# Second norm: the variance of one centred tile from ScalarE's accumulator instead of VectorE's statistics

## The diff under test

The tile n = 9 (SQUARES), the second of the second norm, gets no statistics from VectorE. ScalarE squares its four blocks of the bank into a scratch tile (tf) and adds each row up with the activation's accumulator, straight into the place of the variance. The root of this tile takes 1/128 of the sum through its scale. The rest of the pipeline is as it was; the counts for the waits on VectorE's statistics skip this tile.

```diff
+SQUARES = NG + 1
+def var_count(n):
+    return n + (n < SQUARES)
...
             def ln_stats(n):
+                if n == SQUARES:
+                    return
                 dve.wait_ge(ln_in, n + 1)
...
-                dve.wait_ge(ln_st, TPG * (n + 1))
+                dve.wait_ge(ln_st, TPG * var_count(n))
...
             def ln_root(n, which):
-                act.wait_ge(ln_var, n + 1)
+                if n == SQUARES:
+                    act.wait_ge(sq_sums, 1)
+                else:
+                    act.wait_ge(ln_var, var_count(n))
...
                 nc.scalar.activation(ln_sd[:, n % 4, :], ln_mv[:, n % 4, :, 1], ACT.Sqrt,
-                                     bias=consts[:, which:which + 1]).then_inc(ln_sqrt, 1)
+                                     bias=consts[:, which:which + 1],
+                                     scale=1.0 / P if n == SQUARES else 1.0).then_inc(ln_sqrt, 1)
+
+            def ln_squares(n):
+                act.wait_ge(ln_in, n + 1)
+                for j in range(TPG):
+                    last = nc.scalar.activation(tf[:, 0, j * P:(j + 1) * P], bank[n % 4][:, j * P:(j + 1) * P], ACT.Square,
+                                                accum_out=ln_mv[:, n % 4, j, 1:2])
+                last.then_inc(sq_sums, 1)
...
             for n in range(IN_PARTS):
                 normalise(n)
             ln_root(NG, 1)
+            ln_squares(SQUARES)
             for n in range(NG):
                 if n + IN_PARTS < NG - BN_POOL:
                     normalise(n + IN_PARTS)
```

More of the change, by code:

```diff
@@ L258, in build @@
         padded = sem("padded")
+        sq_sums = sem("sq_sums")
         ln_in, ln_st, ln_var, ln_sqrt, ln_rec, ln_xd, ln_xa, ln_back, ln_out = (
```

## What the kernel has to compute

```python
x = x + conv_bn_relu(_ln_c(x))       # deformable 3x3 convolution, batch norm over all pixels, ReLU
t = _to_tokens(x)                    # 4 images x 1024 pixels, 128 channels
t = t + ffn(_ln_t(t))                # 8 experts, mixed by a softmax of the mean token

def _ln_t(v, eps=1e-05):
    m = jnp.mean(v, axis=-1, keepdims=True)
    s = jnp.var(v, axis=-1, keepdims=True)
    return (v - m) / jnp.sqrt(s + eps)
```

## Where the time went without the edit

| | |
|---|---|
| time, median of 3 runs | 436.17 us (434.81 to 436.40) |
| the profiled execution | 434.88 us |
| its span in the profile | 433.1 us |
| TensorE busy | 419.0 us (97%) |
| VectorE busy | 313.2 us (72%) |
| GpSimd busy | 278.9 us (64%) |
| ScalarE busy | 262.0 us (60%) |
| share of the chain of waits on TensorE | 88% |

### One profiled run, no edit

How to read it: one execution, slowest core, us unless ns; L and a number is a source line. 1 busy time by engine, 2 the same in 40 slices (tenths; PEclk the granted TensorE clock), 3 DMA queues, 4 the chain that set the end, 5 groups by cost and what they waited for, 6 DMA issues and landing times.

```text
span 433.1 us, 7955 instructions
## 1 busy us (share of the span) xinstructions
PE 419.0 (97%) x2862; PEld 367.4 (85%) x2862; DVE 313.2 (72%) x635; ACT 262.0 (60%) x482; POOL 278.9 (64%) x177
## 2 busy tenths in 40 slices
PE   5999999999999999999999999788999999999996
PEld 5774999999999999999999999556888888888884
DVE  3783887879879687797777656976766766666665
ACT  2374667776666676665866545966555555555552
POOL 3553777988768857787576606754566666666663
PEclk9999999999999999999999999999999999999999
DMA  7800000000000000000000032000000000000001
GB/s 236 237 2 2 1 2 2 1 2 2 0 2 2 2 1 2 2 2 0 2 0 2 2 107 90 1 2 0 2 24 0 26 24 0 24 24 0 24 1 48
DMA packets 8229, 9.74 MB, mean 22 GB/s; under 512 B 1516, under 2 KB 5612, under 8 KB 8196
## 3 DMA queue, kind: packets, MB, share of 16 engines
q1 hardware_dynamic: 8196, 9.29, 6.7%
HBM read 7.19 MB, written 2.10 MB: 21 GB/s over the span
## 4 chain that ended last, share of the span: by engine, by line
PE 88%; DVE 3%; POOL 2%; ACT 2%; issue 1%; DMA 1%; SPq 1%; POOLq 0%; DVEq 0%
PE bank L639 23%; PE bank L616 14%; PE bank L477 14%; PE bank L479 14%; PE bank L478 14%; PE bank L521 4%; PE bank L494 1%; PE bank L504 1%; DMA xs<-in_x 1%; PE bank L564 1%; POOL xs L448 1%; PE bank L799 1%; POOL conv L436 1%; DVE xh L901 0%; PE bank L777 0%
## 5 line engine op out<-in xcount | busy, mean ns | idle before, releaser
L295 POOL TENSOR_TENSOR s_p<-hat 128x2048 f32<-128x2048 f32 x36 | 131.6, 3656 | 62.4 <-PE bank L616 55.1
L463 POOL TENSOR_TENSOR h2l<-h2f,h2h 128x512 fp32r<-128x512 f32 x63 | 81.9, 1300 | 57.9 <-ACT h2h L1380 57.8
L1027 DVE TENSOR_TENSOR s_ql<-bank,s_qh 128x512 fp32r<-128x512 f32 x144 | 97.7, 688 | 23.9 <-ACT s_qh L1330 23.7
L1330 ACT CAST s_qh<-bank 128x512 fp32r<-128x512 f32 x144 | 84.4, 587 | 16.6 <-PE bank L616 16.5
L639 PE MATMUL bank<-s_qh,yh 128*128 128x256 f32 x288 | 92.7, 322 | 0.1
L616 PE MATMUL bank<-ident,s_p 128*128 128x128 f32 x576 | 86.0, 272 | 0.4 <-DVE s_ql L1027 0.4
L639 PE MATMUL bank<-s_ql,yh 128*128 128x256 f32 x288 | 81.1, 282 | 0.0
L639 PE MATMUL bank<-s_qh,yl 128*128 128x256 f32 x288 | 80.8, 280 | 0.0
L1272 ACT CAST yh<-bank 128x384 fp32r<-128x384 f32 x96 | 46.0, 480 | 54.2 <-PE bank L479 53.9
L1177 DVE SCALAR_TENSOR_TENSOR h2f<-bank,nrm,wbc 128x512 f32<-128x512 f32 x64 | 47.9, 750 | 38.5 <-PE bank L479 36.5
L1003 DVE TENSOR_TENSOR yl<-bank,yh 128x384 fp32r<-128x384 f32 x96 | 53.2, 556 | 29.1 <-ACT yh L1272 28.5
(11 more groups left out here) (168 smaller groups left out, 720.5 us busy)
## 6 DMA issues: line engine op xcount, KB each, us to landing
xs<-in_x SPq DMA_DIRECT2D x8, 256.0 KB, 5.2
xs<-in_x SPq DMA_DIRECT2D x4, 512.0 KB, 4.4
out<-xs SPq DMA_DIRECT2D x7, 256.0 KB, 2.0
wconv_s<-in_w_conv SPq DMA_DIRECT2D x1, 576.0 KB, 5.9
conv<-in_w SPq DMA_DIRECT2D x1, 512.0 KB, 6.7
conv<-in_w2t SPq DMA_DIRECT2D x1, 512.0 KB, 8.0
conv<-in_wo SPq DMA_DIRECT2D x1, 512.0 KB, 8.6
out<-xs SPq DMA_DIRECT2D x2, 128.0 KB, 1.9
```

The costliest lines, as they stand in the source:

```text
L295: return eng.tensor_tensor(s_p[:, u % 2, bands, :, :], h[:, :, 0:WIN].unsqueeze(3).to_broadcast([P, n, WIN, W]), h[:, :, WIN:HAT].unsqueez ...
L463: nc.gpsimd.tensor_tensor(h2l[:, e % 4, :], h2f[:, e % 4, :], f32(h2h[:, e % 4, :]), ALU.subtract).then_inc(h2_done, 1)
L1027: nc.vector.tensor_tensor(s_ql[:, u % 2, part], bank[n % 3][:, :], f32(s_qh[:, u % 2, part]), ALU.subtract).then_inc(sq_lo, 1)
L1330: nc.scalar.copy(s_qh[:, u % 2, g * GROUP:(g + 1) * GROUP], bank[(4 * u + g) % 3][:, :]).then_inc(sq_hi, 1)
```

## Timing with the edit

New time over old: 1.0039, so close to no change.

With the change the kernel takes 437.21 us (median of 20 executions, 435.43 to 438.65), without it 435.67 us (median of 20, 434.81 to 436.74). The ratio is 1.0039, with a 95% interval of 1.0028 to 1.0050: the change makes the kernel slower by 0.4%, 1.5 us.

What follows compares the result with a forecast made beforehand. The prediction took the second norm's chain to run through GpSimd's residual sums to TensorE's last centring, not VectorE, with the expert layers bound by TensorE. Sum: 436.17 + about 0.6 = 436.8 us, range 435.2 to 438.3.

Steps and rivals of the forecast that it cites:

- Four Squares delay ScalarE's queue by 1.0 us: On ScalarE ahead of normalising convolution tile 4: four queued Squares add about 1.0 us, 1.0 to 1.5 us with accumulator reads.
- The delay goes through GpSimd and the first logits to the last centring: Second norm: delay passes GpSimd and tile 0's logits to the last centring; VectorE's last statistics come 0.8 to 1.3 us later.
- VectorE's 1.24 us are lost: Second norm: VectorE sheds tile 9's statistics and aggregations, 1.24 us, but gains nothing because it waits for GpSimd's data.
- Half a microsecond or so reaches the expert layers: After the last statistics: ScalarE's queue sets the last tile's root, leaving part of the delay unpaid; half a microsecond goes on.
- are bound by TensorE and give nothing back: Expert layers, after the second norm: bound by TensorE, they recover none of the half microsecond of delay reaching them.
- The rival that was named: ScalarE's Squares: some 0.7 us each without overlap, GpSimd delayed 2.8 us, about 438.7 us; slower by over 0.5%, chance 0.11.

## Afterwards

### Why the prediction was right in direction and off by a term

Forecast were 436.8 us, a change within 0.5% and a loss of 0.6 us; measured were 437.21 us and a loss of 1.5 us in the median, 1.6 and 1.1 us in the means of two series. Time, range and direction hold. The sum of the loss does not: it lacked a term as large as the one that it had. That the time came within 0.4 us is in part luck. The sum started from 436.17 us, the median of three executions, where twenty have one of 435.67, and this start, 0.5 us too high, made up for half of the 0.9 us by which the loss was too small.

The main cause: the four Squares stand in ScalarE's queue ahead of the normalisation for which GpSimd waits, and GpSimd's queue, not VectorE's, sets the stage. They put GpSimd's first residual sum back by 1.02 us (268.18 to 269.20). With only the squares added and VectorE's statistics kept, the mean rose by 1.55 us; with only the statistics taken away the ratio was 0.9991 (0.9976 to 1.0006); with the squares moved two activations back and a wait of TensorE filled it was 0.9993 (0.9977 to 1.0010). With the squares moved and nothing filled the ratio was 1.0022 (1.0007 to 1.0038), which speaks against this at first sight; but there the stage from tile 8's root to tile 15's turn back on TensorE took 14.79 us beside 14.75 in the kernel before, and 10 of 12 executions had a fall of the clock, which the profiled one shows ahead of the squares. Over both kernels with the squares moved such falls are 15 in 24 executions, beside 36 in 69 of the kernel before.

Step by step:

- Four Squares delay ScalarE's queue by 1.0 us, up to 1.5 with the accumulators: 0.99 us. Reading an accumulator is an instruction of 0.19 to 0.22 us, but it hides behind its neighbours; a pair starts every 0.25 us. No table is loaded for Square: it starts 0.20 us after the root. The two table loads in the profile, at 0.7 and 287.2 us, take 1.28 us each. The Trainium skill, "ScalarE: Activation LUTs", step "Table-load gate", puts such a load at about 2.7 us with the drain; none shows in this stage.
- The delay goes through GpSimd and the first logits to the last centring, and uses up 0.23 us of slack before VectorE's last statistics: in a second profile of the changed kernel, in which the clock held after the wait, the last centring starts 10.61 us after tile 8's root (279.48 - 268.87) where it started 9.64 us after it before (276.73 - 267.09, by the timelines), and the last statistics came 0.91 us later. Forecast were 0.8 to 1.3.
- VectorE's 1.24 us are lost: nearly. Alone they brought 0.2 to 0.3 us; with the squares there the changed kernel is 0.45 us in the mean and 0.5 us at full clock (435.7 beside 436.2 us) under the kernel that has the squares and keeps the statistics, but these differences are within the noise of 12 and of 4 executions, and the squares of that kernel put the first sum back by 0.15 us more.
- Half a microsecond or so reaches the expert layers: 0.72 us by the profile without a fall; 435.7 beside 435.0 us at full clock. That term was slightly too small.
- The sum ended with expert layers that "are bound by TensorE and give nothing back", and left out what the delay does to TensorE itself. This is the step that failed: the effect of the delay on TensorE's clock stood in the sum at nothing. The kernel before has a wait of 1.02 us ahead of turning tile 10 back and none ahead of the first logits; the changed kernel has one of 1.65 us ahead of the first logits, and in its first profile, within about a microsecond of TensorE's going back to work, its clock fell to 1.2 GHz for some 3 us, at a price of 1.24 us. With that wait filled by matmuls of no use the loss in the mean was 0.76 us (0.2 to 1.3), about the delay, and none of 12 executions had two falls; beside 7 of 32 in the changed kernel that may still be chance.

The fall does not come every time, so its share is counted over executions. A clock of about 0.992 or less, two falls, was seen in 10 of 44 executions of the changed kernel and of the one with the squares added, and in none of 117 of all the others, the kernel before and the filled one among them. So the added delay brings second falls; that it does so by the long wait is the likely way, and the runs do not show it by themselves. Counting one fall for about 0.996, the kernel before has 36 in 69 executions (0.52 each) and the changed kernel 19 + 2 x 7 in 32 (1.03 each). 0.51 more falls of some 1.4 us (half of 438.5 - 435.7) are 0.7 us, and with the 0.7 us of delay the sum is 1.4 us, beside the 1.6 and 1.1 us measured. The Trainium skill, "TensorE: Matmul & The Clock Gate", Part 1, has the clock at half or full rate by how busy TensorE has lately been, and says that the point of the switch varies from run to run of one kernel. The rows agree: 0.50 and 1.00 are the only lasting values, and of two executions with the same 1.65 us of waiting one fell and one did not.

The rival that was named, 0.7 us for each Square with no overlap, did not come: 0.25 us. The fall came without it, at a delay of 1.0 us.

### What to carry to other kernels

Work moved to an idle engine is paid at the place in its queue where it is put in: ask who waits for the instruction behind it. Here the squares were free behind two more activations, as far as the runs resolve (14.79 beside 14.75 us of the stage), and GpSimd waited for the first of the two. When a producer of TensorE is put back, look also at how long TensorE's own wait becomes, for a lower clock after the wait can cost as much again as the delay (here about 0.7 us in the mean beside 0.7 us). And where times fall into groups, compare the groups and the means before a median.

### What the runs showed that was not expected

- The clock can also fall while TensorE is busy all the time. In the six profiles of the experiments it fell between 260.6 and 261.6 us to 0.50, for some 3 us, after a row of matmuls that are only 2, 1 or 8 columns wide (258.2 to 260.3 us), and in the profiles before and after the change, with the same row, it did not. It put tile 8's root back from 267.09 to 268.5 to 268.9 us, and it is the only fall found in the profiles of a kernel without the long wait. That it accounts for the two groups of the kernel before is likely by the prices (436.5 - 434.9 = 1.6 us), but it was not tested.
- What brings the second fall is open in its details. It came after one wait of 1.65 us, and after 0.69 and 1.07 us close together in the kernel with the squares added; in the kernel before, with 1.02 us in that place, its one profile shows none.
